# Eight more one-use x slots in a block of XY, four weight tables between tiles 13 and 25, products at steps 12 and 18

## What was changed

Eight slots are added to x's ring, in block 4 of XY, and are used once, by tiles 14 to 21, which are so loaded without a wait. The slots of the old ring serve tiles 0 to 13 and then 22 on; a tile's wait is for the tile that used its slot last. So tiles 22 to 27 wait for 8 to 13, tiles 28 to 35 for 0 to 7, tiles 36 on again for the tile 14 before. The tables are issued after tiles 13, 17, 21, 25, 40 and 44. The first pair lies in block 5, the second in block 6, and the last two are written over the second pair, so SP waits for the first set of products before it issues each of them. The second set of products moves from step 16 to 18, and with it everything that hangs on MOD_B: gates to step 19, the copy of L776 to 20, the broadcasts and ACT's two row copies to 21. ACT's waits for the blocks are fitted to that.

```diff
-MOD_A, MOD_B, MOD_GAP = 12, 16, 6
+MOD_A, MOD_B = 12, 18
+MOD_AT = (13, 17, 21, 25, 40, 44)
...
-        wm = [flat_block(4 + i // 2)[:, (i % 2) * 2048:(i % 2 + 1) * 2048].rearrange("p (k n) -> p k n", k=QB) for i in range(6)]
+        wm = [flat_block(5 + min(i // 2, 1))[:, (i % 2) * 2048:(i % 2 + 1) * 2048].rearrange("p (k n) -> p k n", k=QB) for i in range(6)]
...
+        xst += [flat_block(4)[:, r * D:(r + 1) * D] for r in range(CB)]
+
         def slot(c):
-            return c % XR if c < NC - 2 else XR + c - (NC - 2)
+            return XR + c - (NC - 2) if c >= NC - 2 else XR + 2 + c - XR if XR <= c < XR + CB else c % XR
+
+        def users(c):
+            return [i for i in range(c + 1) if slot(i) == slot(c)]
 
         def turn(c):
-            return 16 * (c // XR + 1) if c < NC - 2 else 16
+            return 16 * len(users(c))
...
-                if XR <= c < NC - 2:
-                    sp.wait_ge(S["xh_r"], c - XR + 1)
+                if len(users(c)) > 1:
+                    sp.wait_ge(S["xh_r"], users(c)[-2] + 1)
                 sp.dma_start(xst[slot(c)], x_t[:, c, :]).then_inc(x_ld[slot(c)], 16)
 
             for c in range(NC):
                 load_x(c)
-                if c >= XR - 1 and (c - XR + 1) % MOD_GAP == 0 and (c - XR + 1) // MOD_GAP < 6:
-                    i = (c - XR + 1) // MOD_GAP
+                if c in MOD_AT:
+                    i = MOD_AT.index(c)
+                    if i >= 4:
+                        sp.wait_ge(S["mod_mm"], 1)
                     j = MOD_ORDER[i]
                     sp.dma_start(wm[i], wv[:, :, j * D:(j + 1) * D]).then_inc(ld_wm[j], 16)
...
-                if c % CB == 0 and 4 <= c // CB < 7:
-                    act.wait_ge(S["mod_mm"], 1 if c // CB < 6 else 2)
+                if c % CB == 0 and 5 <= c // CB < 7:
+                    act.wait_ge(S["mod_mm"], c // CB - 4)
+                if c == 4 * CB:
+                    act.wait_ge(S["xh_r"], XR + CB)
```

More of the change, by code:

```diff
@@ L211, in adaln_ssm_kernel @@
         ld_wm = [sem(f"ld_wm{j}") for j in range(6)]
-        x_ld = [sem(f"x_ld{r}") for r in range(XR + 2)]
+        x_ld = [sem(f"x_ld{r}") for r in range(len(xst))]
         t_ld = [sem(f"t_ld{r}") for r in range(TR)]
```

## What the kernel has to compute

```python
mod = (silu(c) @ wmod).reshape(1, 6, 1, -1)
sa, ca, ga, sb, cb, gb = (mod[:, i] for i in range(6))
ga = sign(ga) * max(|ga|, 0.25)         # gb likewise
h = layernorm(x) * (1 + ca) + sa
x = x + ga * attn(h)                    # a linear recurrence in time, layernorm, gelu, a matmul, a residual
h = layernorm(x) * (1 + cb) + sb
x = x + gb * ffn(h)
```

## The kernel as it stood

| | us |
|---|---|
| median of 3 runs (837.15 to 838.22) | 837.72 |
| the profiled execution's own time | 836.48 |
| its span, first to last instruction | 834.5 |
| first half's 28 steps, end of ACT's last copy | 115.1 |

### Its profile

The page is one execution under the profiler, slowest core; times in us unless marked ns, Lnnn a source line. Parts: engine busy times, 40 slices in busy tenths (PEclk is TensorE's granted clock), DMA queues, the critical chain, the costliest instruction groups (busy, mean ns, idle before and its releaser), DMA issues. The chain is left out here.

```text
span 834.5 us, 25100 instructions
## 1 busy us (share of the span) xinstructions
PE 744.0 (89%) x10283; PEld 509.5 (61%) x10283; DVE 550.8 (66%) x1249; ACT 422.0 (51%) x897; POOL 470.8 (56%) x657
## 2 busy tenths in 40 slices
PE   5677978898999998887897999999999999999974
PEld 5654866876789987864673455555555555455541
DVE  7755948753453368832554468888888888887766
ACT  1644952110012332100103588888888888888863
POOL 5544640752435522732418898777777778877500
PEclk9878989999999989998897999999999999999986
DMA  8865500229930000249854200222322222231113
GB/s 241 285 238 190 180 2 15 57 68 203 221 81 4 4 16 3 59 115 216 190 130 176 101 1 28 100 80 98 102 102 102 79 99 84 95 102 51 50 52 126
DMA packets 110849, 86.51 MB, mean 104 GB/s; under 512 B 48784, under 2 KB 82192, under 8 KB 110736
## 3 DMA queue, kind: packets, MB, share of 16 engines
q1 hardware_dynamic: 110736, 84.92, 34.5%
HBM read 67.60 MB, written 17.30 MB: 102 GB/s over the span
## 5 line engine op out<-in xcount | busy, mean ns | idle before, releaser
L1137 PE MATMUL PS<-arenaC,arenaA 128*128 128x512 f32 x512 | 242.5, 606 | 0.0
L380 POOL TENSOR_TENSOR arenaC<-arenaA,par 128x512 f32<-128x512 f32 x104 | 107.4, 1041 | 102.0 <-ACT arenaA L570 64.2
L1137 PEld LDWEIGHTS PS<-arenaC,arenaA 128*128 128x128 f32 x512 | 90.4, 191 | 88.0 <-issue 83.5
L626 ACT ACTIVATE arenaA<-PS,ffc 128x256 f32<-128x256 f32 x256 | 128.5, 577 | 17.1 <-PE PS L1184 15.0
L1000 PE MATMUL PS<-arenaA,arenaC 64*64 64x80 f32 x1792 | 121.5, 237 | 14.5 <-DVE arenaC L713 14.2
L901 DVE SCALAR_TENSOR_TENSOR PS<-arenaA,ffc,PS 128x256 f32<-128x256 f32 x224 | 108.9, 486 | 27.4 <-ACT arenaA L626 9.2
L1003 PE MATMUL PS<-arenaA,arenaC 64*64 64x64 f32 x1792 | 118.9, 222 | 0.0
L713 DVE STREAM_TRANSPOSE arenaC<-arenaC 128x512 f32<-128x512 f32 x104 | 73.3, 706 | 62.4 <-POOL arenaC L380 57.0
L1000 PEld LDWEIGHTS PS<-arenaA,arenaC 64*64 64x64 f32 x1792 | 93.1, 139 | 20.8 <-DVE arenaC L713 12.3
L725 DVE TENSOR_TENSOR XY<-PS,arenaA 128x256 f32<-128x256 f32 x128 | 48.4, 420 | 81.5 <-PE PS L1111 81.3
L1003 PEld LDWEIGHTS PS<-arenaA,arenaC 64*64 64x64 f32 x1792 | 97.8, 138 | 0.3 <-issue 0.3
(11 more groups left out here) (174 smaller groups left out, 1192.1 us busy)
## 6 DMA issues: line engine op xcount, KB each, us to landing
arenaC<-kernel_taps SPq DMA_DIRECT2D x64, 256.0 KB, 4.0
arenaC<-in_L_attn_x SPq DMA_DIRECT2D x32, 256.0 KB, 4.5
XY<-in_L_attn_x SPq DMA_DIRECT2D x32, 256.0 KB, 6.0
arenaC<-kernel_taps SPq DMA_DIRECT2D x64, 128.0 KB, 4.2
arenaC<-in_L_attn_x SPq DMA_DIRECT2D x15, 512.0 KB, 3.6
out<-arenaC SPq DMA_DIRECT2D x15, 512.0 KB, 2.7
XY<-in_L_wmod SPq DMA_DIRECT2D x6, 1024.0 KB, 8.0
XY<-in_L_attn_x SPq DMA_DIRECT2D x11, 512.0 KB, 3.6
```

The source lines that it names most:

```text
L380: gp.tensor_tensor(BDs[:, step % BDR, :, :].rearrange("p g (a m) -> p g a m", m=NS), src, msk, ALU.mult).then_inc(S["bdp_r"], 1)
L626: act.activation(rr[:, h % RELU_RING, :], PS[:, bank, 0:FP * P], ACT.Relu, scale=W1c[:, h:h + 1], bias=b1c[:, h:h + 1]).then_inc(S["relu_r ...
L1137: mm = pe.matmul(PS[:, 2 + t, :], zT[:, u % 2, q, t * P:(t + 1) * P], WoT[:, q, :], start=False, stop=(q == QB - 1))
```

## Expected

It took the first 28 steps to be bound by PE's waits for tables and slow products, then ACT's tail. -10.4 - 6.3 + 1.2 = -15.5 from 836.48 gave 821.0, plus 1.24 for the median: 822.2 us, range 817.0 to 828.5.

## On the chip

The edit saved 1.2% of the run time.

The changed kernel took 827.17 us, median of 4 runs (825.65 to 831.05), against 837.43 for the kernel before beside it (4 runs): a ratio of 0.988, 95% interval 0.9852 to 0.9908. The profiled execution took 826.79 us, its span is 824.8. All medians here take in every run, the ratios only those in the fast state; one of the eight runs of slots_only took 1059.7 us, at a mean granted clock of 0.65.

What follows compares the result with a forecast made beforehand.

Steps and rivals of the forecast that it cites:

- One of its own signs of being wrong: Listed failures: fourth table after 44.7, repeated DVE tile waits, a product set of 6 us or more, ACT's tail over 20.3.
- Stage 1, the products: Up to step 12's copies (-10.4 us): 4.91 us wait gone, first products 3.4 us at the full clock, bounds 3.4 and 6.5.
- Stage 1, the queue: Loads from 22.8 us run without a gap, slot waits don't bind; fourth table there at 39.7, tile 26 at 40.4.
- Stage 1, the clock of step 11: PE's step 11 was given 42.5 to 44.7 us; the clock choice was made for the products behind it only.
- Stage 2, the sixth table: Steps 13 to 20 (-6.3 us): last table lands at 67.2, a new PE wait of 2.6 us at step 18.
- Stage 2, "loads that come 5 us or more ahead of their use": SP's new waits for the first products cost nothing, since loads queued behind them come 5 us or more early.
- Stage 3: Tail to step 27: two row copies of 0.6 us each enter ACT's bound stretch, +1.2 us.
- The first (no wait for table 5): Rival: the last table lands by 64.6, no new wait at step 18; -18 to -19, 819.2 us; chance 0.25.
- The second, the lower clock: Rival: one or both sets of products stay at the lower clock, giving back 3.1 or 6.2: 825.3 to 828.4; chance 0.18.
- The third: Rival: the second set of products gains nothing because its table comes late; only stage 1 gains, 828.5 us; chance 0.06.
- The fourth: Rival: the queue moves only 186 GB/s, so the kernel gets slower, 847.6 us; decides below 208 GB/s; chance 0.03.

Runs made afterwards that it cites:

- slots_only: The change with tables issued after tiles 13, 19, 25, 31, 37 and 43 as before and the second products back at step 16: 829.81 us.
- modb16: The change with the second set of products at step 16 instead of 18: 833.25 us.
- t4_38: The change with the fifth table issued after tile 38 instead of 40: 831.02 us.
- short_queue: The change with SP also waiting, before each of tiles 14 to 35, until the tile four before has landed: 825.56 us.
- after_again: The changed kernel measured and profiled a second time without any edit: 828.19 us, ratio 0.9902 to the kernel before.
- t3_27: The change with the fourth table issued after tile 27 instead of 25: 825.72 us.
- tables_only: The kernel before with its own slots and rooms, tables issued after tiles 13, 17, 21, 25, 37 and 43, second products at step 16: 830.06 us.
- pair18: The change with the fourth table after tile 27 and the last two after tiles 37 and 38, second products at step 18: 822.93 us.
- before_b18: The kernel before with only the second set of products moved from step 16 to 18: 835.75 us, ratio 0.9991.
- the pair kernels: The change with tables after tiles 13, 17, 21, 27, 37 and 38; second products at 16, at 18, or at 16 with SP's extra wait: 823.37, 822.93, 825.16 us.

## Afterwards

### Why the prediction was right or wrong

The direction, the place and all three signs were right, and 827.2 lies in the range of 817.0 to 828.5. But that range is 11.5 us wide and reaches up to a rival's value; the forecast itself is 5 us low, its sum of -15.5 stands against -10.3 and, measured again, -7.8, and no stage brought what it was given. One of its own signs of being wrong came true: ACT's tail took 20.9 us, over 20.3. Of its parts:

- **Stage 1, the products.** Right: the 4.91 us wait is gone, and 3.64 us at the full clock stand against the 3.4 taken. The choice between the two clock levels held in the change's two profiles, but not by much: in modb16, t4_38 and short_queue, which have the same products at the same place, they took 4.65, 4.43 and 4.58 us, also with no idle time before them, because the lower clock of step 11 lasted on into them (a granted clock of 0.77, 0.80 and 0.78 over them).
- **Stage 1, the queue.** The walk gave 28.1, 33.4 and 39.7 for tables 1 to 3, measured were 28.5, 34.0 and 40.9. What failed is "slot waits don't bind: 25 wants tile 11 normalised, near 31.6". In the kernel before that had ended at 32.3; now PE's step 7 ended 1.6 us later through the issue gap, tile 11 was normalised at 33.9, and tile 25 was issued only then, 2.5 us behind tile 24. The fourth table and tile 26 behind it came late by that: 41.5 instead of 40.4.
- **Stage 1, the clock of step 11.** The forecast gave step 11 2.2 us and kept the lower clock for the products only. PE had been idle for 3.20 us before this step, not before the products, and it took 3.8 us. The later start (1.4 us) and the slower step (1.5) are the 2.9 us that stage 1 is short. The fourth table behind tile 27 takes the wait away: 50.4 to 52.3 in four profiles, against 54.0 to 55.6.
- **Stage 2, the sixth table.** It was to be issued near 59.9 and land at 67.2. It was issued at 62.5, since tile 30 was normalised later by what stage 1 had lost, and took 8.0 us instead of 7.3. The products started 17.4 us behind step 12's copies instead of 16.1, which is 1.3 of the 1.9 us missing; the forecast's wait of 2.6 us did not appear on PE only because PE itself was late, at 71.5. The rest is 0.2 us of the products and part of PE's wait of 1.66 us before step 20, for DVE, which had waited 1.94 us for tile 45 behind that table.
- **Stage 2, "loads that come 5 us or more ahead of their use".** Plainly wrong. Tile 41 went out at 58.9 behind the fifth table and was wanted at 61.5; DVE waited 3.76 us, and PE ran step 17 at the lower clock (3.9 us). But this wait did not set the length of the stage by itself: where it was 1.8 us (after_again) and 2.0 us (t4_38), and step 17 ran at the full clock, step 20's copies came no earlier, since the sixth table landed at 70.6 and 71.9.
- **Stage 3.** The term was 1.2 and measured 1.8. "PE's step 22 waits for them, but its own step takes less than ACT's" was the error: PE's step 22 can't start until ACT has made the copies, so ACT then waits for PE, 0.18 and 0.40 us, the same in every profile of that order but t3_27's (timeline of ACT):

```profile
87.34 0.28 ACT L557 ACTIVATE arenaA<-PS 128x128 f32<-128x128 f32 x1 [0.18 <-PE PS L1013]
...
89.99 0.28 ACT L557 ACTIVATE arenaA<-PS 128x128 f32<-128x128 f32 x1 [0.40 <-PE PS L1013]
```

- **Rivals.** The first (no wait for table 5) is what the profile shows, without its gain. The second, the lower clock, came true at other steps than the products. The third did not come: the second set's stage is 4.4 us shorter; modb16, with the set at step 16, shows what it describes. The fourth did not come: the queue moved 325 GB/s over 33 to 42, against the 208 at which it would have decided.
- **The clock and the queue's rate.** The Trainium skill's advice in "TensorE: Matmul & The Clock Gate", section HAM oscillation, is to keep PE from waiting for DMA. The traces agree: the six sets of products behind a wait of 4.3 us or more took 5.0 to 6.5 us, the five behind 0.35 to 2.5 us took 3.6. A wait of DVE for DMA is enough: in all profiles together, step 0 left out, PE was idle for 3 us or more for DVE's transpose before twelve steps; eleven of them ran at the lower clock, in 3.5 to 4.1 us instead of 2.25; the twelfth (tables_only, step 8, after 3.01 us) ran at the full one. On the limit of about 358 GB/s in the Trainium skill, "DMA: Bandwidth & Descriptors", section Specifications, the changed kernel's trace disagrees again: 1.55 MB in the 4 us from 24 to 28 are 389 GB/s.

What stays open: the profiled executions differ by up to 6.2 us in what comes behind step 27, where all kernels do the same work. Up to 1.6 us of it lie in the first 60 us behind it and the rest before 376 us, where the granted clock differs from profile to profile (in the 30 us that begin 260 us behind step 27 it is 0.89 in the changed kernel and 0.72 in pair18); from there to the end they run alike to 0.1 us. The change's own two profiles differ by 0.9 us there. Whether an earlier start brings the rest about or it is chance, six runs of a kernel that spread over 8 us can't tell; no run was spent on it alone.

### What to carry to other kernels

A bulk load costs by what stands behind it in the queue: place it where the consumer of the small loads has the most tiles in hand (here right behind tiles 27 and 37), and not as early as it can go. When a wait on the path goes, look at once for what is a microsecond behind it; here tile 41, the sixth table and VectorE's own work stood within some 3 us of each other, and the one single repair of the second stage that was tried (t4_38) did not pay. And give TensorE's step behind a wait of 3 us or more its price at the lower clock (here 3.5 to 4.1 us instead of 2.25), also where the wait is another engine's. Profile the same kernel twice before reading a difference of a microsecond or two.

### What the runs showed that was not expected

- The second half of the price of a wait for a table is the clock. Products of the same eight or sixteen matmuls, by PE's idle time just before them: 3.63 or 3.64 us after up to 2.5 us, 5.32 after 4.32 (slots_only), 5.90 after 4.91, 6.08 after 5.12 (tables_only), 6.48 after 5.22, 5.04 after 6.24 (before_b18), 6.28 after 7.77 (modb16). Idle time just before is not all: three first sets took 4.4 to 4.7 us after none, where the lower clock of step 11 lasted on into them (short_queue, modb16, t4_38).
- TensorE can stop for up to 2.0 us in the middle of a step with nothing waited for when the data queue is full. With SP waiting for the tile four before, the gaps shrank from 3.2 to 1.1 us in sum, and from 3.0 to 0.9 in the pair kernels. No gain in time from that is shown.
- Two changes that each remove the same wait by another way (more slots, earlier tables) brought 7.0 and 6.5 us at step 12's copies alone and, in four profiles, 5.8 to 7.5 together.
